# Reordering the first projections of each attention batch: query, self key, key, with the self product ahead of the low key part

### Which function is being tuned?

```python
x = x + einsum('bij,bjk->bik', T[steps - 1], x)                 # layer 0
x = x + einsum('bnh,boh->bno', x, W1[subject]) + b1[subject]    # layer 1: gives x2
# layer 2: seq1 = x2, seq2 = fside, 16 heads of 32
query = seq2 + b_self
key   = concatenate([seq1 + b_prev, seq2 + b_self], 1)
value = concatenate([seq1, seq2], 1)
q, k, v = split_heads(query @ Wq + bq), split_heads(key @ Wk + bk), split_heads(value @ Wv + bv)
score_prev = einsum('bhqd,bhkd->bhqk', q, k[:, :, :512]) * SCALE   # masked by length
score_self = (q * k[:, :, 512:]).sum(-1, keepdims=True) * SCALE    # row by row
weights = softmax(concatenate([score_prev, score_self], -1))
attn = weights[..., :-1] @ v[:, :, :512] + weights[..., -1:] * v[:, :, 512:]
x = x + attn @ Wo + bo
x = x + einsum('bti,bio->bto', x, W3[cat]) + b3[cat]            # layer 3
```

### Which lines change?

In each batch, self key 0 takes the second place on TensorE (unit 5, bank `gb1`) and key 0 the third (unit 6, bank `gb0`). The waits that guard the banks move with them: key 0 now waits until the high query has been read from `gb0`, value unit 7 waits for the self product, and value unit 8 for the low key part. VectorE makes `self_product(i, 0)` ahead of `split_k(i, 0)`. In batch 0 the self product gets a wait for its bias.

```diff
-U_Q, U_K, U_KSELF, U_VSELF, U_V = (4, 11, 15, 19), (5, 12, 16, 20), (6, 14, 18, 22), (13, 17, 21, 23), (7, 8, 9, 10)
+U_Q, U_K, U_KSELF, U_VSELF, U_V = (4, 11, 15, 19), (6, 12, 16, 20), (5, 14, 18, 22), (13, 17, 21, 23), (7, 8, 9, 10)
...
                 chunk(U_K[g], kc, lambda h: wk_s[:, h, kc, cols(g)], lambda h: x2_s[:, h, kc],
-                      ((x2_part, C * i + 4), (v_ready, C * i + 4), (prod_ready, G * i + 2), (prod_ready, G * i + 3))[g])
+                      ((qhi_ready, G * i + 1), (v_ready, C * i + 4), (prod_ready, G * i + 2), (prod_ready, G * i + 3))[g])
...
                 chunk(U_KSELF[g], kc, lambda h: wk_s[:, h, kc, cols(g)], lambda h: ts_s[:, h, kc],
-                      ((qhi_ready, G * i + 1), (k_split, G * i + 2), (k_split, G * i + 3), (k_split, G * i + 4))[g])
+                      ((x2_part, C * i + 4), (k_split, G * i + 2), (k_split, G * i + 3), (k_split, G * i + 4))[g])
...
                 chunk(U_V[m], kc, lambda h: x2_s[:, h, kc, cols(m)], lambda h: wv_s[:, h, kc],
-                      ((k_split, G * i + 1), (prod_ready, G * i + 1), (v_ready, C * i + 1), (v_ready, C * i + 2))[m])
+                      ((prod_ready, G * i + 1), (k_split, G * i + 1), (v_ready, C * i + 1), (v_ready, C * i + 2))[m])
...
-                for kc in range(C):
-                    key(i, 0, kc)
                 if at_start(i):
                     bias_columns(1)
                 for kc in range(C):
                     self_key(i, 0, kc)
+                for kc in range(C):
+                    key(i, 0, kc)
...
                 dve.wait_ge(q_split, G * i + g + 1)
+                if at_start(i) and g == 0:
+                    dve.wait_ge(bias_ready, 3)
                 dve.scalar_tensor_tensor(out=q_f[:, :], in0=gb[U_KSELF[g] % 2][:, :], scalar=bcol[:, BKSELF, g:g + 1],
...
+                self_product(i, 0)
                 split_k(i, 0)
                 if at_start(i):
                     for n in range(C):
                         weight_lo(1, wv_s, n, raw[:, n])
-                self_product(i, 0)
```

### Where does the old version spend its time?

One profiled execution on the slowest core, in us unless ns is written; L12 is line 12 of the kernel. 1 busy time (PEld: TensorE's weight loads), 2 busy tenths in 40 slices (PEclk: granted clock), 3 DMA queues, 4 the chain that ended last, 5 costly groups with the idle time before them and its releaser, 6 DMA issues. The chain is left out here.

```text
span 1544.6 us, 18957 instructions
## 1 busy us (share of the span) xinstructions
PE 1391.0 (90%) x6368; PEld 910.9 (59%) x6368; DVE 785.8 (51%) x1235; ACT 586.2 (38%) x855; POOL 577.1 (37%) x248
## 2 busy tenths in 40 slices
PE   7997998879989799997999979999799997999988
PEld 5654577545775456754576545765457664576635
DVE  4464643546444564355643556435564365634653
ACT  4342532425325244253342433424343333433343
POOL 4134530345304453054440543406434154332532
PEclk9999999999999899999999989999899999999989
DMA  6564333433335332444235342353413525133330
GB/s 201 156 204 111 115 96 117 145 107 111 95 124 150 109 102 89 141 131 122 88 99 153 109 130 80 110 157 94 148 63 130 150 81 177 54 127 107 116 130 28
DMA packets 75945, 183.71 MB, mean 119 GB/s; under 512 B 11751, under 2 KB 12007, under 8 KB 67420
## 3 DMA queue, kind: packets, MB, share of 16 engines
q1 hardware_dynamic: 75912, 183.28, 38.3%
HBM read 122.38 MB, written 60.87 MB: 119 GB/s over the span
## 5 line engine op out<-in xcount | busy, mean ns | idle before, releaser
L932 POOL TENSOR_TENSOR probs<-probs 128x2048 f32<-128x2048 f32 x80 | 366.8, 4594 | 483.1 <-PE pv L606 483.0
L1069 DVE TENSOR_REDUCE mx<-sc 128x2 f32<-128x1024 f32 x256 | 313.4, 1224 | 142.5 <-PE sc L551 140.3
L773 ACT ACTIVATE probs<-sc 128x1024 f32<-128x1024 f32 x256 | 246.9, 1024 | 42.0 <-PE sc L567 41.9
L567 PE MATMUL sc<-qst,kst 101*128 101x512 f32 x512 | 175.6, 438 | 29.2 <-DVE qst L1100 14.9
L916 POOL TENSOR_TENSOR wblk<-raw,wblk 128x512 fp32r<-128x512 f32 x92 | 118.6, 1296 | 180.7 <-ACT wblk L717 180.1
L551 PE MATMUL sc<-kst,qst 97*128 97x512 f32 x512 | 169.0, 412 | 2.2 <-DVE mx L1069 1.9
L567 PEld LDWEIGHTS sc<-qst,kst 101*128 101x128 f32 x512 | 82.5, 191 | 142.9 <-ACT probs L773 108.8
L606 PE MATMUL pv<-probs,v_sb 128*32 128x512 f32 x1024 | 139.0, 615 | 0.3 <-ACT probs L773 0.3
L929 POOL TENSOR_TENSOR qk_lo<-q_f,q_hi 128x512 fp32r<-128x512 f32 x32 | 41.2, 1288 | 234.2 <-ACT q_hi L727 222.8
L395 PE MATMUL gb<-ts_s,wk_s 128*128 128x512 f32 x128 | 60.7, 475 | 73.2 <-DVE qk_lo L1059 73.2
L551 PEld LDWEIGHTS sc<-kst,qst 97*128 97x128 f32 x512 | 92.5, 190 | 48.0 <-issue 25.9
(11 more groups left out here) (135 smaller groups left out, 2553.1 us busy)
## 6 DMA issues: line engine op xcount, KB each, us to landing
kst<-qk_rows SPq DMA_DIRECT2D x32, 768.0 KB
qst<-qk_rows SPq DMA_DIRECT2D x32, 768.0 KB
raw<-in_w_blk SPq DMA_DIRECT2D x64, 256.0 KB, 2.6
qk_rows<-q_hi SPq DMA_DIRECT2D x64, 256.0 KB, 2.3
qk_rows<-qk_lo SPq DMA_DIRECT2D x64, 256.0 KB, 2.0
qk_rows<-k_hi SPq DMA_DIRECT2D x64, 256.0 KB, 2.3
ts_s<-wo_parts SPq DMA_DIRECT2D x16, 1024.0 KB, 5.8
raw<-in_Tt SPq DMA_DIRECT2D x32, 256.0 KB, 3.5
```

Of the source, the lines that this page charges most:

```text
L567: mm = pe.matmul(sc[t % 2][:, j], kst[0:K_ALL, slot, h0 + j, cols(c)], qst[0:K_ALL, slot, h0 + j, :], start=True, stop=True)
L773: act.activation(probs[:, t // 2, 2 * (t % 2):2 * (t % 2) + 2], sc[t % 2][:, :, :], ACT.Exp).then_inc(probs_ready, 1)
L932: pool.tensor_tensor(probs[:, c], probs[:, c], probs[:, other], ALU.add).then_inc(ready, 1)
L1069: dve.tensor_reduce(mx[:, c, h0:h0 + 2], sc[t % 2][:, :, :], AX.X, ALU.max).then_inc(red_ready, 1)
```

### How long did it take before?

| | |
|---|---|
| median of 3 runs | 1551.23 us (1543.72 to 1553.76) |
| the profiled execution's own time | 1546.41 us |
| its span | 1544.6 us |
| mean granted TensorE clock | 0.967 |
| TensorE matmul busy | 1391.0 us, 90% |
| TensorE weight load busy | 910.9 us, 59% |
| VectorE busy | 785.8 us, 51% |
| ScalarE busy | 586.2 us, 38% |
| GpSimd busy | 577.1 us, 37% |
| DMA | 183.71 MB, mean 119 GB/s |

### What was predicted before the run?

TensorE was taken as the limit, with the key's split, stores and loads nearly as late. About +1.1 us in seven batches (+8) and about -2 in batch 1 gave +6 us, 1557 us; range 1545 to 1571 us.

### Did it help?

The edit cost 2.1% of the run time.

The changed kernel takes 1582.99 us (median of 4 runs, 1577.81 to 1589.66), the kernel before 1552.18 us beside it: a ratio of 1.0212, with a 95% interval of 1.0151 to 1.0273. It is 31 us slower. The prediction had 1557 us and 1545 to 1571 us as its range. The profiled execution has a span of 1576.0 us, 31.4 us over the 1544.6 us of before.

The account below looks back on a forecast made before the run.

Parts of the forecast that it names:

- The time in hand of the loads: Before the first score tile: loads of kst and qst had 1.3 to 1.9 us to spare; tile moves 0.8 to 1.4 us per batch.
- Half clock: Slow side only: new idle time before the score tiles could bring half clock, 1 to 2 us per batch, about 1570 us.
- The gain: First value unit: TensorE's wait for the low key part goes, 1.79 us in batch 1, little or nothing in the others.
- Batch 0: Counted among the seven batches forecast to lose about 1.1 us each, from the later first score tile.

### Why was the prediction wrong?

The direction and the mechanism were right: a key made one unit later makes its stores and the loads of `kst` and `qst` later, and TensorE waits ahead of the first score tile. Two sizes were wrong in the main: the time that the loads had in hand, and the half clock, which the sum left out. The measured 31 us are about 16 us more of idle time, net, and about 15 us of half clock.

**The time in hand of the loads (mis-sized).** The prediction read the end of the loads from a window of the DMA engines (445 to 446 us in batch 2), and so gave the chain 1.3 to 1.9 us to spare and a delay of 0.8 to 1.4 us per batch. But the window counts packets by their start: the last one of the loads ended at 446.28, 1.0 us ahead of the first score tile. And the tile can start only when the loads have signalled. In the changed kernel, where TensorE waits for them, that is 8.6 to 9.1 us after their issue, in six of the seven batches 0.7 us after the last packet (0.5 us in the last batch). Before, TensorE came to that tile 9.0 to 9.3 us after the issue in batches 2 to 7. Compared batch by batch there were 0.0 to 0.7 us in hand, 0.3 us in the mean, not 1.3 to 1.9. Comparing batches of the same clock up to the tile, those at full clock take 19.5 us from query 0 to the first score tile instead of 17.7 (+1.8), and those with half clock in it 21.0 instead of 18.8 (+2.2). TensorE sat 2.2 us for `qst` in seven batches, 15.3 us. The Trainium skill, page "DMA: Bandwidth & Descriptors", section "Anatomy of one DMA — SWDGE (gpsimd) path", says of transfers issued by GpSimd that the semaphore update can't fire until the last byte is confirmed landed. These loads are issued by SyncE, and the trace shows the same order: about 0.7 us between their last packet and the tile.

**Half clock (left out of the sum).** The sum held no term for it; it stood in the range alone, as 1 to 2 us per batch, and the average came out at that size, 14.8 us over eight batches. After the 2.2 us pause the granted clock fell to 0.50 in five of the seven batches that had it, in a stretch where it was 1.00 before, and the way from the first score tile to the first probability tile (matmuls that the change does not touch) grew from 18.0 us to as much as 22.8 us. In all, half clock rose from 102.3 to 133.1 us, an estimated 15.4 us of time. The trace of the kernel before could have given the term: behind its pause of 2.42 or 2.62 us for the side sequence `ts_s` at query 0, half clock followed in five of eight batches, and at full clock the way from there to the first score tile took 17.7 us (batches 3 and 6), with half clock 18.8 us (batches 2, 4, 5 and 7).

The evidence that this is the idle time and not the new order:

| kernel | waits for the loads ahead of the first score tile, us | batches with over 19 us to the first probability tile | that stretch, 8 batches, us | half clock, us |
|---|---|---|---|---|
| before | 0 | 0 | 143.4 | 102.3 |
| changed | 15.3 | 5 | 158.2 | 133.1 |
| changed, pause filled with useless matmuls | 1.8 | 0 | 143.9 | 106.8 |
| changed, `qst` loaded ahead of the key's stores | 6.0 (6.8 with one that the profile puts down to nothing) | 1 | 147.7 | 126.3 |
| before, loads 1.5 us later | 8.5 | 3 | 150.6 | 126.2 |
| before, loads later by two stores | 18.3 | 7 | 164.7 | 160.4 |
| changed, value weights first in batch 0 | 18.4 | 5 | 161.4 | 136.4 |

With the old order and the loads made late, the kernel took 1593 us against 1548 us; with the new order and ten useless matmuls in the pause, 1568.6 us against 1546.9 us, at the kernel before's clock in that stretch. In the runs of these two kernels the granted clock over the whole kernel was 0.947 to 0.950 and 0.959 to 0.968, in those of the changed kernel 0.949 to 0.958. So the main cause of the measured outcome is the late loads of group 0: the pause itself (15.3 us) and the half clock that follows it (about 15 us). The Trainium skill, page "TensorE: Matmul & The Clock Gate", section "What's actually happening", calls the throttled state the default that activity releases; the trace agrees in that the same tiles ran at half clock behind the pause and at full clock behind matmuls that computed nothing.

**The gain (right in size, small).** The wait at the first value unit went, 1.79 us in batch 1 and 0.23 us in batches 3 and 6. In batch 1 the first score tile comes 1.4 us earlier after query 0 than before (19.5 us instead of 20.8), where -2 us was forecast; the new pause for `qst` is already in this number.

**Batch 0 (mis-sized).** It had been put at about +1.1 us and cost 3.9 us up to its first score tile. The value weights are split behind the key on ScalarE and VectorE, so a later key made TensorE wait 2.2 us for them; another 0.8 us were a new wait at the bias columns. With them made first, the load wait took their place (2.46 us), and only 1.0 us was won.

**What stays open.** With `qst` loaded early, batches 2 to 7 were back at their old times in both stretches, yet the kernel took 1562.6 us and not 1547. Batch 0 had 4.6 us of it up to its first score tile, and batch 1 a 4.0 us load wait with its half clock, but 4.5 us of slower matmuls lay between the first probability tile and the last product, where the change puts no new wait. Some of the changed kernel's half clock may be of that kind. Nor is it settled why two batches with the same 2.2 us pause kept the full clock behind it, and three of the batches behind the longer pause at query 0 in the kernel before.

### What carries over to other kernels?

Reordering equal work on the busiest engine moves the deadlines of what hangs on each piece; here the unit pushed back headed the longest chain outside that engine (split, store, load, signal), which had only a few tenths of a microsecond in hand. Measure such a chain from issue to the first instruction that really waited for it, not to the end of DMA traffic. Look too at what the clock does behind the pauses that a kernel already has. And price a new pause of TensorE at more than its length: here 15 us of waits came with 15 us of half clock.

### What did the runs show of the hardware that was not expected?

The cost of a pause was no fixed multiple of its length. In the old order with one store ahead of the loads, waits of 0.8 to 1.3 us left half clock behind the first score tile in three of eight batches; with `qst` loaded early, waits of 0.8 to 1.1 us did so in none of three. With two stores, the waits of 2.2 to 2.8 us did so in seven of seven batches, and 18.3 us of waits came with 58 us more at half clock, an estimated 29 us of time. With the value weights made first, 18.4 us of waits came with 34 us more. Filling the pause with ten matmuls removed the half clock in that stretch in all eight batches.

Three 256 KB stores issued just behind a 768 KB load on the same queue landed 6.4 us after the last of them was issued (250.74 to 257.18, one batch), where the same stores in batch 2 of the changed kernel had landed 2.55 us after it (440.23 to 442.78).
